# Shared expert's output projection and part of the router issued between the units of attention, causal mask added by TensorE

## The edit

Of the 32 blocks of the shared expert's output projection 8 stay where they were; the other 24 are issued matmul by matmul, three for every four units of attention, up to unit 512. VectorE evicts them instead of ScalarE. The second half of the router's scoring passes, its small VectorE operations (now a generator, one step per unit), its count matmuls and its scatters are issued between the units as well. The causal mask is no longer a VectorE product after the exponential: for a diagonal unit TensorE first writes identity x mask (0 or -1e30) into the bank and the scores are added to it. Weight conversions are paced at one per 24 units instead of one per 12, 4 more are issued earlier, and the remaining ones go into the visits of the first half of the experts. The first expert weights are fetched late in attention instead of along it. The attention output is kept in DRAM by head pair, so its stores are contiguous per partition and its loads are not. The router's constants and scratch tiles move within SBUF, and the x tiles for the scoring are loaded through two buffers instead of three.

```diff
-    d["mask01"] = np.where(ki <= qi, 1.0, 0.0).astype(BF)
+    d["mneg"] = np.where(ki <= qi, 0.0, -1e30).astype(BF)
...
+        if q > 0:
+            pool_cv(g, s, aps, dram, k)
+            k += 1
...
     te.wait_ge(s["v_rb"], 16)
     te.wait_ge(s["s_rg"], 112)
     te.wait_ge(s["v_h"], 61)
-    for d in range(32):
-        i, half = d // 2, d % 2
+    for d in range(ND0):
+        for k in range(16):
+            pe_down(te, t, s, 16 * d + k)
+
+
+ND0 = 8
+
+
+def dbank(d):
+    return 4 + d if d < 4 else 2 + d % 2
+
+
+def pe_down(te, t, s, m):
+
+    d, mc = m // 16, m % 16
+    i, half = d // 2, d % 2
+    if mc == 0:
+        if d in (4, 5):
+            te.wait_ge(s["v_h"], 64)
         if d == 8:
             te.wait_ge(s["v_h"], 62)
         if d == 16:
             te.wait_ge(s["v_h"], 63)
-        if d == 24:
-            te.wait_ge(s["v_h"], 64)
-        if d >= 4:
-            te.wait_ge(s["s_yd"], d - 3)
-        for mc in range(16):
-            last = te.matmul(t.pb[4 + d % 4][:], t.hp[:, mc, tk(i)], t.wd[:, mc, cs(half)],
-                             start=(mc == 0), stop=(mc == 15))
-        last.then_inc(s["p_dn"], 1)
+        if d >= 6:
+            te.wait_ge(s["v_yd"], d - 1)
+    ins = te.matmul(t.pb[dbank(d)][:], t.hp[:, mc, tk(i)], t.wd[:, mc, cs(half)],
+                    start=(mc == 0), stop=(mc == 15))
+    if mc == 15:
+        ins.then_inc(s["p_dn"], 1)
 
 def act_shared(a, t, s):
...
-    for d in range(32):
-        a.wait_ge(s["p_dn"], d + 1)
-        if d >= 2:
-            a.wait_ge(s[f"ysd{d % 2}_yp"], 16 * (d // 2))
-        a.activation(t.ysb[d % 2][:], t.pb[4 + d % 4][:], AF.Copy).then_inc(s["s_yd"], 1)
...
+    for d in range(ND0):
+        dve_yd(v, t, s, d)
+
+
+def dve_yd(v, t, s, d):
+    v.wait_ge(s["p_dn"], d + 1)
+    if d >= 2:
+        v.wait_ge(s[f"ysd{d % 2}_yp"], 16 * (d // 2))
+    v.tensor_copy(t.ysb[d % 2][:], t.pb[dbank(d)][:]).then_inc(s["v_yd"], 1)
 
 def pe_router(te, t, s):
     te.wait_ge(s["v_route"], R_M)
-    te.wait_ge(s["const2"], 112)
+    te.wait_ge(s["const3"], 48)
     M = t.Mb[:].rearrange("p i e -> p (i e)")
     te.matmul(t.pb[0][:, 0:128], t.upx[:], M[:, 120:248], start=True, stop=False)
     for k in range(1, 16):
...
     v.wait_ge(s["v_rt"], 128)
+    v.memset(t.zero[:], 0.0).then_inc(s["v_i"], 1)
+    v.wait_ge(s["const3"], 48)
...
     n = own(v.tensor_tensor(L[:], lg, col(t.rs[:], 8), ALU.mult))
+    yield "step"
     n = own(v.tensor_tensor(LB[:], L[:], beta, ALU.add))
...
+    yield "counts"
     v.wait_ge(s["p_ct"], 1)
...
             for b in range(8):
                 g.wait_ge(s[f"stg{b}_w"], 128)
             g.dma_start(out=t.wd[:], in_=aps["sdn"]).then_inc(s["wd"], 16)
-        elif mc > 7:
+        elif mc > 3:
             pool_cv(g, s, aps, dram, k)
             k += 1
-    for u in (52, 56, 60):
-        g.wait_ge(s["p_u"], u)
-        pool_cv(g, s, aps, dram, k)
-        k += 1
-    g.wait_ge(s["v_route"], R_SLOT)
-    g.wait_ge(s["const2"], 112)
-    g.wait_ge(s["tos"], 16)
-    for i in range(NT):
-        for sl in (t.slot1, t.slot2):
-            g.indirect_dma_start(out=dram["tos"], out_offset=bass.IndirectOffsetOnAxis(
-                ap=sl[:, i:i + 1], axis=0), in_=t.tokid[:, i:i + 1],
-                in_offset=None).then_inc(s["tosw"], 16)
-    return k
+    g.wait_ge(s["p_u"], 58)
+    pool_cv(g, s, aps, dram, k)
+    return k + 1
+
+
+def pool_scatter(g, t, s, dram, i):
+    if i == 0:
+        g.wait_ge(s["v_route"], R_SLOT)
+        g.wait_ge(s["const2"], 64)
+        g.wait_ge(s["tos"], 16)
+    for sl in (t.slot1, t.slot2):
+        g.indirect_dma_start(out=dram["tos"], out_offset=bass.IndirectOffsetOnAxis(
+            ap=sl[:, i:i + 1], axis=0), in_=t.tokid[:, i:i + 1],
+            in_offset=None).then_inc(s["tosw"], 16)
+
+
+def sp_xload(sp, t, s, aps, i):
+    if i >= 2:
+        sp.wait_ge(s["v_rt"], 8 * (i - 1))
+    else:
+        sp.wait_ge(s["v_xb"], NT)
+    sp.dma_start(out=t.xf[i % 2][:], in_=aps["x"][tk(i), :]).then_inc(s[f"xin{i % 2}"], 16)
+
+
+def sp_yd(sp, t, s, dram, d):
+    sp.wait_ge(s["v_yd"], d + 1)
+    sp.dma_start(out=dram["sh"][tk(d // 2), cs(d % 2)],
+                 in_=t.ysb[d % 2][:]).then_inc(s[f"ysd{d % 2}_yp"], 16)
 
 def sp_shared(sp, t, s, aps, dram):
-    def xload(i):
-        if i >= 3:
-            sp.wait_ge(s["v_rt"], 8 * (i - 2))
-        else:
-            sp.wait_ge(s["v_xb"], NT)
-        sp.dma_start(out=t.xf[i % 3][:], in_=aps["x"][tk(i), :]).then_inc(s[f"xin{i % 3}"], 16)
-
-    for i in range(11):
-        xload(i)
+    for i in range(9):
+        sp_xload(sp, t, s, aps, i)
     wait_lat_stores(sp, s)
     sp.wait_ge(s["p_u"], 64)
     sp.wait_ge(s["v_h"], 64)
...
         sp.dma_start(out=t.V[:, 4 * q:4 * q + 4, :],
                      in_=dram["v"][4 * q:4 * q + 4].rearrange("k p h d -> p k (h d)")
                      ).then_inc(s["vl"], 16)
-    for h in range(2):
-        sp_head(sp, t, s, dram, h)
-    for d in range(32):
-        sp.wait_ge(s["s_yd"], d + 1)
-        sp.dma_start(out=dram["sh"][tk(d // 2), cs(d % 2)],
-                     in_=t.ysb[d % 2][:]).then_inc(s[f"ysd{d % 2}_yp"], 16)
-        if d in (2, 5, 8, 11, 14):
-            xload(11 + (d - 2) // 3)
-    sp.wait_ge(s["v_i"], 2)
-    sp.dma_start(out=dram["tos"].rearrange("(p j) o -> p (j o)", p=128),
-                 in_=t.zero[:]).then_inc(s["tos"], 16)
+        if q == 0:
+            sp_head(sp, t, s, dram, 0)
+    for d in range(ND0):
+        sp_yd(sp, t, s, dram, d)
+        if d == 1:
+            sp_xload(sp, t, s, aps, 9)
+        if d == 3:
+            sp_head(sp, t, s, dram, 1)
 
...
 
 UNITS = list(units())
 DIAG = [g * 4 <= kt for _, g, kt in UNITS]
-NDIAG = [sum(DIAG[:i + 1]) for i in range(len(DIAG))]
+U_SCORE = 4
+U_ROUTE = U_SCORE + 129
+U_CT = U_ROUTE + 24
+U_DVECT = U_CT + 4
+U_TT = 340
+
+
+def n_down(u):
+
+    return min(512, 16 * ND0 + 3 * u // 4)
+
+
+def down_ready(u):
+
+    if u == 0:
+        return range(0)
+    return range(n_down(u - 1) // 16, n_down(u) // 16)
 
 def sp_head(sp, t, s, dram, h):
...
 def pe_att(te, t, s):
     te.wait_ge(s["vl"], 64)
-    te.wait_ge(s["s_yd"], 32)
+    te.wait_ge(s["v_yd"], 4)
+    te.wait_ge(s["const2"], 64)
...
             te.wait_ge(s["s_ex"], u - 1)
         q0 = max(512 * g, 128 * kt)
         n = 512 * (g + 1) - q0
-        te.matmul(t.pb[4 + u % 2][:, 0:n], t.kh[h % 2][:, tk(kt)], t.qh[h % 2][:, q0:q0 + n],
-                  start=True, stop=True).then_inc(s["p_sc"], 1)
+        b = t.pb[4 + u % 2]
+        if DIAG[u]:
+            te.matmul(b[:, 0:128], t.idb[:], t.mneg[:], start=True, stop=False,
+                      skip_group_check=True)
+        te.matmul(b[:, 0:n], t.kh[h % 2][:, tk(kt)], t.qh[h % 2][:, q0:q0 + n],
+                  start=not DIAG[u], stop=True, skip_group_check=True).then_inc(s["p_sc"], 1)
 
     def av(u):
         h, g, kt = UNITS[u]
         G = 4 * h + g
-        if DIAG[u]:
-            te.wait_ge(s["v_mk"], NDIAG[u])
         te.wait_ge(s["s_ex"], u + 1)
         if kt == 0 and G >= 2:
             te.wait_ge(s["v_ao"], G - 1)
...
         last.then_inc(s["p_av"], 1)
 
     for u in range(640):
-        if u == 120:
+        if u == U_CT:
+            pe_router(te, t, s)
+        if u == U_TT:
             te.wait_ge(s["tos"], 32)
             te.transpose(t.pb[0][:, 0:NJ], t.tosr[:], t.idf[0:NJ, 0:NJ]).then_inc(s["p_tt"], 1)
         score(u)
+        for m in range(n_down(u), n_down(u + 1)):
+            pe_down(te, t, s, m)
         if u >= 2:
             av(u - 2)
     av(638)
...
 
 def act_att(a, t, s):
-    a.wait_ge(s["v_i"], 2)
+    a.wait_ge(s["v_i"], 1)
     for u in range(640):
+        if u == U_CT:
+            act_router(a, t, s)
         h, g, kt = UNITS[u]
         n = 512 - 128 * max(0, kt - 4 * g)
         a.wait_ge(s["p_sc"], u + 1)
         if u >= 4:
             a.wait_ge(s["p_av"], u - 3)
+        else:
+            a.wait_ge(s["v_t"], 64)
         a.activation(t.eT[u % 4][:, 0:n], t.pb[4 + u % 2][:, 0:n], AF.Exp,
                      bias=t.neg10[:], scale=SCALE).then_inc(s["s_ex"], 1)
 
 def dve_att(v, t, s):
     G = 0
-    for u in range(642):
-        if u == 130:
+    router = dve_router(v, t, s)
+    stage = "step"
+    for u in range(643):
+        if U_SCORE <= u < U_SCORE + 128 and (u - U_SCORE) % 2 == 0:
+            dve_score(v, t, s, 64 + (u - U_SCORE) // 2)
+        if u >= U_ROUTE and stage != "end" and (stage != "counts" or u >= U_DVECT):
+            stage = next(router, "end")
+        if u == U_TT + 4:
             v.wait_ge(s["p_tt"], 1)
             v.tensor_copy(t.tos[:], t.pb[0][:, 0:NJ]).then_inc(s["v_route"], 1)
-        if u < 640 and DIAG[u]:
-            v.wait_ge(s["s_ex"], u + 1)
-            v.tensor_tensor(t.eT[u % 4][:, 0:128], t.eT[u % 4][:, 0:128], t.mask01[:],
-                            ALU.mult).then_inc(s["v_mk"], 1)
-        if u < 2 or UNITS[u - 2][2] != 4 * UNITS[u - 2][1] + 3:
```

(105 more changed lines are left out.)

25 lines of the change are left out of this document (9 added, 16 removed).

## The program it belongs to

```python
xn = _layernorm(x)
# attention of layer 0
q, k = concat([q_content, q_rope]), concat([k_content, k_rope])     # 96 per head
scores = einsum('bhqd,bhkd->bhqk', q, k) * scale
scores = where(causal, scores, -inf)
out = einsum('bhqk,bhkd->bhqd', softmax(scores), v) ... @ W_o
# experts of layer 0
logits = xt @ gate_w.T
idx = top_k(logits + beta, 2); c = sigmoid(logits[idx]) scattered to [tokens, 8]
eo = silu(xt @ gate_proj[e]) * (xt @ up_proj[e]) @ down_proj[e]
shared = silu(xt @ shared_gate) * (xt @ shared_up) @ shared_down
x = x + s * silu(combined + shared)
# then layer 1: token mixing with a scan over the batch, and a plain FFN
```

## Baseline

| what | us |
|---|---|
| median of 3 runs | 3387.94 (3377.23 to 3533.5) |
| the profiled execution: its time | 3368.47 |
| span of its slowest core (core 7) | 3366.7 |
| spans of all cores | 3272.8 to 3366.7 |
| granted TensorE clock, mean of core 7 | 0.838 |
| busy: PE, PEld, DVE, ACT, POOL | 2654.4, 1282.9, 1154.0, 1036.3, 779.4 |

### Its profile

How to read it: one execution, slowest core, us unless ns; L and a number is a source line. 1 busy time by engine, 2 the same in 40 slices (tenths; PEclk the granted TensorE clock), 3 DMA queues, 4 the chain that set the end, 5 groups by cost and what they waited for, 6 DMA issues and landing times.

```text
span 3366.7 us, 44372 instructions; the slowest of 8 cores (3272.8 to 3366.7 us)
## 1 busy us (share of the span) xinstructions
PE 2654.4 (79%) x13953; PEld 1282.9 (38%) x13953; DVE 1154.0 (34%) x2017; ACT 1036.3 (31%) x1691; POOL 779.4 (23%) x874
## 2 busy tenths in 40 slices
PE   4667998844847286897989697889666787999998
PEld 2223443322424143443444343434333333444443
DVE  3323778411111021221212132223363534555533
ACT  2432111144747275332333122222133014123120
POOL 2211000130100000464555354455222101000000
PEclk9878999955555555898999898999878998999999
DMA  7655788269999894349274849584687986666563
GB/s 166 155 158 119 128 131 181 76 65 132 124 183 177 121 125 64 82 99 268 76 198 115 248 110 233 172 224 133 183 225 197 231 221 227 209 205 195 157 197 119
DMA packets 240754, 541.02 MB, mean 161 GB/s; under 512 B 92525, under 2 KB 104980, under 8 KB 226196
## 3 DMA queue, kind: packets, MB, share of 16 engines
q0 software_dynamic: 105184, 250.34, 41.8%
q1 hardware_dynamic: 135348, 287.85, 26.6%
HBM read 1089.34 MB, written 185.70 MB: 379 GB/s over the span
## 4 chain that ended last, share of the span: by engine, by line
PE 57%; DMA 21%; SPq 6%; issue 5%; ACT 4%; another core or an unknown queue 3%; DVE 3%; POOL 1%; ACTq 0%; DVEq 0%; POOLq 0%
PE pb L1293 7%; PE pb L1268 6%; PE pb L1277 6%; PE pb L1066 5%; PE pb L1550 5%; PE pb L1523 5%; DMA xg<-d_xn,tos 5%; SPq L1047 4%; PE pb L1544 4%; PE pb L794 3%; PE pb L788 3%; PE pb L812 3%; PE pb L1079 3%; DMA ring<-l1w 2%
## 5 line engine op out<-in xcount | busy, mean ns | idle before, releaser
L1066 PE MATMUL pb<-qh,kh 96*128 96x512 bf16 (+3 forms) x640 | 333.6, 524 | 225.9 <-DMA qh<-d_qr 132.1
L1104 ACT ACTIVATE eT<-pb,c_neg 128x512 bf16<-128x512 f32 (+3 forms) x640 | 382.2, 622 | 315.2 <-PE pb L1079 194.7
L1164 POOL DMA_INDIRECT wg<-egt,idxg x312 | 312.4, 1001 | 370.6 <-PE pb L1277 256.6
L1268 PE MATMUL pb<-wg,xT 128*128 128x512 bf16 x1248 | 316.1, 398 | 5.5 <-issue 1.9
L1277 PE MATMUL pb<-wu,xT 128*128 128x512 bf16 x1248 | 300.9, 385 | 11.4 <-DMA wu<-d_ut,idxu 11.3
L1368 DVE SCALAR_TENSOR_TENSOR ett<-eth,pb 128x512 f32<-128x512 f32 x156 | 106.9, 685 | 585.8 <-ACT eth L1332 564.2
L1293 PE MATMUL pb<-wdn,hT 128*128 128x512 bf16 x1248 | 282.0, 379 | 11.2 <-DVE h L1374 9.0
L1079 PE MATMUL pb<-V,eT 128*128 128x65 bf16 x2176 | 242.0, 245 | 16.1 <-DVE eT L1116 7.9
L1116 DVE TENSOR_TENSOR eT<-eT,c_mask 128x128 bf16<-128x128 bf16 x256 | 57.2, 225 | 546.3 <-ACT eT L1104 543.9
L1523 PE MATMUL pb<-cxn,ring 128*128 128x512 bf16 x1024 | 242.7, 394 | 2.2 <-ACT h L1653 2.1
L1550 PE MATMUL pb<-ring,h 128*128 128x512 bf16 x1024 | 228.8, 382 | 19.7 <-DMA ring<-l1w 19.2
(11 more groups left out here) (199 smaller groups left out, 3172.9 us busy)
## 6 DMA issues: line engine op xcount, KB each, us to landing
ring<-d_wl SPq DMA_DIRECT2D x264, 256.0 KB, 3.1
d_y<-yb SPq DMA_DIRECT2D x78, 512.0 KB
d_ut<-eut POOLq DMA_DIRECT2D x32, 1024.0 KB
d_dt<-edt POOLq DMA_DIRECT2D x32, 1024.0 KB
ring<-l1w POOLq DMA_DIRECT2D x88, 256.0 KB, 10.1
d_wl<-ring SPq DMA_DIRECT2D x88, 256.0 KB, 10.6
yp<-d_y SPq DMA_DIRECT2D x39, 512.0 KB
xf<-x SPq DMA_DIRECT2D x32, 512.0 KB, 7.8
```

Of the source, the lines that this page charges most:

```text
L1066: te.matmul(t.pb[4 + u % 2][:, 0:n], t.kh[h % 2][:, tk(kt)], t.qh[h % 2][:, q0:q0 + n], start=True, stop=True).then_inc(s["p_sc"], 1)
L1104: a.activation(t.eT[u % 4][:, 0:n], t.pb[4 + u % 2][:, 0:n], AF.Exp, bias=t.neg10[:], scale=SCALE).then_inc(s["s_ex"], 1)
L1164: g.indirect_dma_start(out=t.wg[st][:, c, :, :].rearrange("p a b -> p (a b)"), out_offset=None, in_=aps["egt"], in_offset=ix(ap=t.idxg[:, ...
L1268: last = te.matmul(t.pb[b][:], t.xT[v % 2][:, kc, :], t.wg[st][:, 2 * sub + kc // 4, kc % 4, :], start=(kc == 0), stop=(kc == 7))
```

## A guess before measuring

Attention's floor was taken to depend on the clock: TensorE's 598 us at half clock, ScalarE's 377 us at full clock. About 265 us saved against about 30 us given back led to 3150 us, range 3060 to 3310.

## Timing with the edit

The kernel after took a median of 3239.01 us (4 runs) against 3383.63 us of the kernel before: the ratio is 0.95, with a 95% interval of 0.94 to 0.96. Its profiled execution took 3199.16 us. In some executions the cores of one die ran at a lower granted clock and took longer: ratios leave these out (two of the experiments had too few others for a ratio), and the stages of the experiments are means over cores 4 to 7, which were undisturbed in every profiled execution.

What follows compares the result with a forecast made beforehand.

Steps and rivals of the forecast that it cites:

- 265 us saved: From projection to end of attention: saving expected with a mostly raised clock and some relapses, about 265 us.
- 30 us given back: V and head 0 loading under 8 projection steps, 23 conversions in the experts, attention output read in 256-byte pieces: about 30 us.
- 110 us of saving at half clock: Attention at half clock: TensorE needs 598 us, some 650 with gaps, so about 110 us saved.
- 310 us at full clock: Attention at full clock: TensorE needs about 300 us, ScalarE's 377 sets the pace, about 450 with gaps; 310 us saved.
- The waits for head loads would mostly go: In attention: about 27 conversions leave and stores become contiguous, so most of 132 us of TensorE waits should go.
- The router's 30 us would vanish: Between projection and attention: the router's 30 us, TensorE almost idle, vanish into attention, where VectorE has room.
- The inserted matmuls would mostly hold the clock, with relapses: In attention: warm start, no router gap, long matmuls between short ones; mostly raised clock held likelier, about 265 us saved.
- The rival of no gain: Attention stays at clock 0.50, head loads block, experts await conversions: about 3400 us; chances: within 2% 0.11, slower 0.04.

## Afterwards

### Why the prediction was right or wrong

The main cause of the measured 5% is that attention no longer waits for its loads, and that 384 projection matmuls now run inside it, mostly at twice the clock. From the first projection matmul to the end of attention the kernel went from 822 to 537 us. On cores 4 to 7, where it went from 823 to 525 us, the end of the load waits gave 191 us, the router and the mask 1 us and the insertion of the matmuls 105 us. The latent stage (+35 us) and the experts (+105 us) gave half of the gain back.

**The time and its direction** were right: 3150 us forecast in a range of 3060 to 3310, 3239.01 us measured, ratio 0.95. The sum was 265 us saved and 30 us given back; measured were 285 and about 145 (35 in the latent stage, 105 with the experts, 5 in layer 1). That the 265 us came so near is in part luck. The prediction allowed 110 us of saving at half clock and 310 us at full clock, so it put 200 us on the clock. The runs had 191 us saved at half clock by the load waits alone, and 105 us for the insertion with its clock: one piece was set too low and the other too high.

**The waits for head loads would mostly go: right, and larger than the 132 us named.** With only the contiguous stores and the sparser conversions put into the kernel before, the time from the first projection matmul to the end of attention fell by 191 us on cores 4 to 7 (822.7 to 631.7) while the clock stayed at 0.50. On core 5 TensorE had waited 133.5 us for head loads and 39.8 us for the load of the token list, which stands in the same queue. The prediction gave the conversions and the stores a share each. The runs say otherwise: contiguous stores alone saved 188 us of this part, sparser conversions alone 187 us, both 191 us. It is a collision of many small pieces with a dense stream of large transfers, and taking away either side ends it. The 2048 pieces of one store needed 98 us beside conversions and 2.6 us where none was under way. In the kernel after only the sparser conversions are needed: with the stores put back into 256-byte pieces this part took 510 us, with the conversions put back to one per 12 units 645 us, against 525 us. The Trainium skill says in "DMA: Bandwidth & Descriptors", section "SWDGE vs HWDGE vs iDMA", that software-made and hardware-made descriptors feed different queues inside each DMA engine, and that the engine takes turns between them. By that rule a store of 2048 pieces, 128 per engine, would wait for at most one conversion packet per piece; with the 1.13 us that the 8 KB packets took on average in the trace at 916 to 966 us of core 5 that makes at most some 145 us, an estimate. A store took 108 us from issue to landing (median), and the pieces that needed 98 us met 0.75 packets of 4 KB and more from GpSimd's queue each. So the size agrees, but no run shows the turns themselves. That such a store landed after 9.7 us with half the conversions is measured.

**The router's 30 us would vanish: wrong.** The kernel after with the whole projection in front, which has the router between the units and the mask on TensorE, needs 630.5 us for this part, against 631.7 us for the kernel before with contiguous stores and sparser conversions. The 30 us, read as the router's, were hardly its work: attention had begun before them, and in the trace of the kernel before ScalarE made only six exponentials from 665 to 708 us of core 7, while GpSimd issued its 32 scatters of the token list from 662 to 701 us. Two of the waits:

```profile
693.13 0.69 ACT L1104 ACTIVATE eT<-pb,c_neg 128x512 bf16<-128x512 f32 x1 [13.94 <-remote]
707.10 0.69 ACT L1104 ACTIVATE eT<-pb,c_neg 128x512 bf16<-128x512 f32 x1 [13.29 <-remote]
```

The kernel after has the same stall in the middle of attention, where 48 units took 88 us instead of some 32 (by the 299 in 200 us behind them). Spreading the scatters over 64 units brought 7.5 us, so what makes the stall stays open. The mask's own share was not tried.

**The inserted matmuls would mostly hold the clock, with relapses: right.** With the 384 matmuls back in front this part took 105 us longer, and attention ran at a clock of 0.50 to 0.57 throughout (core 5, in stretches of 50 us). In the kernel after the clock is 1.00 in the stretches with inserted matmuls, falls in the stall at the scatters (0.67 from 712 to 800 us), comes back, and falls for good at 1000 us, when the insertions have ended: the last 107 us run at 0.53. TensorE was busy 44 of 50 us at either level, and stayed at the low one. The Trainium skill's "TensorE: Matmul & The Clock Gate", section "HAM oscillation — how this bites in real kernels", has the clock fall in waits for data. The trace agrees where there was one: with conversions every 12 units in the kernel after, a wait of 21.0 us for a head load on core 5 came with a clock of 0.76 (1041 to 1091 us), against 0.93 in the 50 us ahead. The last fall of the kernel after had no such wait. Of the 105 us, 82 are projection that no longer stands in front, and attention became 23 us shorter although it took the matmuls in. How much of this the clock gave was not told apart by a run. The counts (66 or 67 units per 50 us at 0.50, 77 at 1.00, which also carry 3 inserted matmuls per 4 units) show both.

**The term that failed is what is given back: 30 us forecast, about 145 us measured.** Two pieces of it:

- The conversions that left attention for the experts. On cores 4 to 7 the experts took 1006 us with none, 1030 us with 6, 1086 us with 21, 1094 us with 23 and 1117 us with 26: about 4 us for each. The experts of core 5, before and after:

```profile
1358.00:2355.00 997.00, 904.57 (x4993) 441.42 (x4994) 261.32 (x391) 280.20 (x390) 533.86 (x542) 0.96 0.72 197
```

```profile
1105.00:2220.00 1115.00, 923.47 (x4993) 447.92 (x4992) 264.13 (x390) 291.09 (x390) 548.01 (x565) 0.91 0.85 197
```

TensorE's wait there for the gathered tokens went from 75.8 to 148.8 us and for the up weights from 7.7 to 38.5 us. GpSimd, which issues both, stood only 2.7 us for a conversion in the experts of the kernel after (core 5), so the gathers were not held back by its program. A mean DMA share of 0.72 looked like room and was not.

```profile
PE pb L1252 <- DMA xg<-d_xn,tos: 75.8, 14, 12.9
PE pb L1277 <- DMA wu<-d_ut,idxu: 7.7, 5, 2.5
```

```profile
PE pb L1369 <- DMA xg<-d_xn,tos: 148.8, 15, 23.8
PE pb L1394 <- DMA wu<-d_ut,idxu: 38.5, 12, 6.6
```

- The three conversions added to the latent stage, which the prediction did not count at all: without them the first projection matmul came 33 us earlier.

The later reads of the attention output in 256-byte pieces, which the prediction had in its 30 us, are small: with the old layout back in the kernel after, layer 1 took 4 us less on cores 4 to 7.

The conversions can't simply stay where they were. In the kernel before with contiguous stores alone they were not done when attention ended, and TensorE idled 126 us; in the kernel after at one per 12 units they cost attention 120 us and returned 65 us.

**The rival of no gain** (half clock throughout, loads still blocking, 3400 us) did not come: with the projection back in front the loads stopped blocking at the half clock too. The inserted matmuls at the half clock were in no run.

### What to carry to other kernels

A wait for a load is not always cured at the load: look at what stands ahead of it in the same queue (here an issue of 43.7 us behind a store in 256-byte pieces), and test each side of a collision alone before crediting both. Work moved off one stage is priced in the stage that receives it, also where its DMA share is below 0.75: here each conversion of 1 MB cost about 4 us there. Long independent matmuls put between short ones that wait for another engine can cost nothing there: attention took in 384 of them and became 23 us shorter, at a clock of 1.00 that it did not have without them. Here the clock fell when they ran out, so spreading them to the end of the stage is worth a try; no run did it.

### What the runs showed of the hardware

- Attention's dependent chain of short matmuls kept TensorE busy 44 of 50 us, and yet its granted clock stayed at 0.50 for 400 us on end (core 5 from 764 to 1164 us, in the kernel before with contiguous stores and sparser conversions).
- At twice the clock this chain, with 3 inserted matmuls per 4 units, was only 15% faster: 77 units against 67 per 50 us. ScalarE was then busy 44.11 of the 50 us, with 621 ns for one exponential.
- A store of 512 KB in 256-byte pieces took 2.6 us from its first to its last piece with nothing beside it, and 98 us while the packets of GpSimd's queue, conversions above all, took 94.3% of the DMA engines' time (kernel before, core 5).
- While GpSimd issued scatters, ScalarE's steps grew to as much as 13 us, with no semaphore of the trace to account for it. Core 3 in the kernel after, two such steps, and the last scatter of the burst:

```profile
739.89 0.69 ACT L1185 ACTIVATE eT<-pb,c_neg 128x512 bf16<-128x512 f32 x1 [12.49 <-remote]
753.72 0.69 ACT L1185 ACTIVATE eT<-pb,c_neg 128x512 bf16<-128x512 f32 x1 [13.14 <-remote]
```

```profile
751.69 0.97 POOL L1040 DMA_INDIRECT d_tos<-c_tokid,slot  x1 [0.27 <-issue]
```

  The releaser "remote" means another core or a queue that the profile does not know. The cause is not known; with the scatters spread out, waits of up to 7.5 us of this kind were still there on core 5.
